# Input products of a recurrent layer by single tokens, and full products by column halves

## The diff under test

The input products `r_x`, `z_x` and `c_x` are made for one token of a tile at a time (`e` is 0 or 1, 64 columns of moving data), with the waits that belong to each token's columns; the r product of the very first token, which no step uses, is left out of the order. The products of the latents, keys, values, mix, second projection and output (but for the last tile's output) go through `halves`. All engine orders but GpSimd's are new; two single fills (matmuls on zeros) are gone. Cut to the core, with two stretches of `PE_ORDER`:

```diff
 PE_ORDER = [
...
-    ("c_x", 0), ("z_x", 0), ("mix", 1), ("r_x", 0), ("r", 1, 0), ("r", 1, 1), ("z", 1), ("h2", 1), ("c_turn", 2),
+    ("fill", 2), ("c_x", 0, 0),
+    ("r_x", 0, 1), ("z_x", 0, 0), ("mix", 1), ("c_x", 0, 1), ("r", 1, 0), ("r", 1, 1), ("z_x", 0, 1), ("h2", 1),
+    ("z", 1), ("c_turn", 2), ...
...
-    ("r", 7, 1), ("z", 7), ("out", 2), ("c", 7, 0), ("c", 7, 1), ("xg_turn", 4), ("r_x", 4), ("z_x", 4), ("r", 8, 0),
-    ("r", 8, 1), ("z", 8), ("c_x", 4), ("c", 8, 0), ("c", 8, 1), ("out", 3), ("r", 9, 0), ("r", 9, 1), ("z", 9),
-    ("c", 9, 0), ("c", 9, 1), ("out", 4, 0), ("out", 4, 1),
+    ("c_x", 3, 1), ("c", 7, 0), ("c", 7, 1), ("xg_turn", 4), ("r_x", 4, 0), ("r", 8, 0), ("r", 8, 1), ("z_x", 4, 0),
+    ("z", 8), ("c_x", 4, 0), ("c", 8, 0), ("c", 8, 1), ("r_x", 4, 1), ("out", 3), ("c_x", 4, 1), ("r", 9, 0),
+    ("r", 9, 1), ("z_x", 4, 1), ("z", 9), ("c", 9, 0), ("c", 9, 1), ("out", 4, 0), ("out", 4, 1),
 ]
...
-                        mm = nc.tensor.matmul(v_bank(j)[:, par * D:(par + 1) * D], both_halves(j, par),
-                                              w_kv[0:KVR, D:2 * D], start=True, stop=True)
+                        mm = halves(v_bank(j)[:, par * D:(par + 1) * D], both_halves(j, par), w_kv[0:KVR, D:2 * D], True,
+                                    True)
...
-                        mm = nc.tensor.matmul(turn_ps[:, 0:D], prod_v[:, j, s, :, :].rearrange("p h d -> p (h d)"),
-                                              ident[:, :], start=(s == 0), stop=(s == n - 1))
+                        mm = halves(turn_ps[:, 0:D], prod_v[:, j, s, :, :].rearrange("p h d -> p (h d)"), ident[:, :],
+                                    s == 0, s == n - 1)
...
                 if stage == "r_x":
+                    e = part[0]
                     pe.wait_ge(s_xgT, j + 1)
...
                     for m in range(KC):
                         if j:
-                            pe.wait_ge(s_rh[m], 2 * j - 1)
-                        halves(r_ps[m][:, 0:2 * B], w_x(RG, m), xgT[:, j, :], True, False)
+                            pe.wait_ge(s_rh[m], 2 * j - 1 + e)
+                        halves(cols(r_ps[m], e), w_x(RG, m), xgT[:, j, e * B:(e + 1) * B], j == 0 or e == 0, False)
                 if stage == "z_x":
+                    e = part[0]
...
-                    if j:
-                        pe.wait_ge(s_hs[0], 2 * j)
-                        pe.wait_ge(s_hs[1], 2 * j)
+                    if j + e:
+                        pe.wait_ge(s_hs[0], 2 * j + e)
+                        pe.wait_ge(s_hs[1], 2 * j + e)
...
                     for m in range(KC):
-                        mm = halves(z_ps[:, 2 * m * B:2 * (m + 1) * B], w_x(ZG, m), xgT[:, j, :], m == 0, j == 0)
-                    if j == 0:
+                        mm = halves(z_cols(m, e), w_x(ZG, m), xgT[:, j, e * B:(e + 1) * B], e == 0 and m == 0,
+                                    j == 0 and e == 0)
+                    if j == 0 and e == 0:
                         mm.then_inc(s_z_ps, 1)
...
-                        mm = nc.tensor.matmul(mm_ps[rows_, 0:D], hs[:, kc, steps, :].rearrange("p s b -> p (s b)"),
-                                              w_o(kc), start=(j < NT - 1 and kc == 0), stop=(kc == KC - 1))
+                        states = hs[:, kc, steps, :].rearrange("p s b -> p (s b)")
+                        if j < NT - 1:
+                            mm = halves(mm_ps[:, 0:D], states, w_o(kc), kc == 0, kc == KC - 1)
+                        else:
+                            mm = nc.tensor.matmul(mm_ps[rows_, 0:D], states, w_o(kc), start=False, stop=(kc == KC - 1))
```

More of the change, by code:

```diff
@@ L81 @@
 PE_ORDER = [
[L82 to L86, removed]
-    ("c_x", 0), ("z_x", 0), ("mix", 1), ("r_x", 0), ("r", 1, 0), ("r", 1, 1), ("z", 1), ("h2", 1), ("c_turn", 2),
[9 rows of a table removed]
+    ("fill", 1), ("x_turn", 0), ("proj", 0, 0), ("affine", 0), ("x_turn", 1), ("prep_lat", 0), ("proj", 1, 0),
+    ("proj", 1, 1), ("h1_turn", 0), ("x_turn", 2), ("lat", 0), ("rope", 0), ("fill", 6), ("proj", 2, 0),
+    ("c_turn", 0), ("h1_turn", 1), ("proj", 2, 1), ("lat", 1), ("v", 0), ("k", 0), ("q", 0), ("fill", 9),
+    ("c_turn", 1), ("fill", 5), ("k", 1), ("q", 1), ("mix", 0), ("k", 2), ("h2", 0), ("q", 2), ("v", 1),
+    ("h1_turn", 2), ("fill", 5), ("lat", 2), ("v", 2), ("fill", 1), ("xg_turn", 0), ("fill", 2), ("c_x", 0, 0),
+    ("r_x", 0, 1), ("z_x", 0, 0), ("mix", 1), ("c_x", 0, 1), ("r", 1, 0), ("r", 1, 1), ("z_x", 0, 1), ("h2", 1),
[11 rows of a table added]
 ]
 ACT_ORDER = [
-    ("xT", 0), ("affine", 0), ("xT", 1), ("prep_k", 0), ("h1T", 0), ("prep_q", 0), ("prep_q", 1), ("rope", 0),
-    ("xT", 2), ("prep_k", 1), ("h1T", 1), ("ckvT", 0), ("cqT", 0), ("v", 0), ("k", 0), ("exp", 0), ("ckvT", 1),
[1 row of a table removed]
+    ("xT", 0), ("affine", 0), ("xT", 1), ("prep_q", 0), ("prep_q", 1), ("h1T", 0), ("prep_k", 0), ("xT", 2),
+    ("rope", 0), ("prep_k", 1), ("cqT", 0), ("h1T", 1), ("ckvT", 0), ("v", 0), ("k", 0), ("exp", 0), ("ckvT", 1),
[1 row of a table added]
     ("tc", 0, 1), ("tz", 0, 0), ("tz", 0, 1), ("onT", 1), ("tr", 1, 0), ("tr", 1, 1), ("exp", 2), ("tz", 1, 0),
[5 rows of a table removed]
[5 rows of a table added]
     ("ot", 1), ("tr", 6, 0), ("tr", 6, 1), ("tz", 6, 0), ("tz", 6, 1), ("tc", 6, 0), ("tc", 6, 1), ("onT", 4),
[1 row of a table removed]
[1 row of a table added]
     ("tr", 8, 0), ("tr", 8, 1), ("tz", 8, 0), ("tz", 8, 1), ("tc", 8, 0), ("tc", 8, 1), ("ot", 3), ("tr", 9, 0),
@@ L116 @@
     ("prep_tok", 0), ("stats_tok", 0), ("h1", 0), ("prep_lat", 0), ("stats_h1", 0), ("stats_tok", 1),
-    ("stats_lat", 0), ("hg", 1), ("cn", 0), ("stats_h1", 1), ("stats_lat", 1), ("stats_tok", 2), ("prod", 0, 0),
+    ("stats_lat", 0), ("hg", 1), ("cn", 0), ("stats_h1", 1), ("stats_tok", 2), ("stats_lat", 1), ("prod", 0, 0),
     ("reduce", 0, 0), ("cn", 1), ("softmax", 0), ("hg", 2), ("pn", 0), ("weigh", 0), ("stats_h1", 2), ("prod", 1, 0),
-    ("reduce", 1, 0), ("softmax", 1), ("h2", 0), ("prod", 2, 0), ("pn", 1), ("xg", 0), ("stats_lat", 2),
+    ("reduce", 1, 0), ("softmax", 1), ("h2", 0), ("pn", 1), ("xg", 0), ("prod", 2, 0), ("stats_lat", 2),
     ("prod", 2, 1), ("reduce", 2, 0), ("reduce", 2, 1), ("move", 0, 0), ("move", 0, 1), ("hs", 0, 0), ("hs", 0, 1),
-    ("cn", 2), ("softmax", 2), ("rh", 1, 0), ("rh", 1, 1), ("h2", 1), ("keep", 1), ("pn", 2), ("xg", 1),
-    ("move", 1, 0), ("move", 1, 1), ("hs", 1, 0), ("hs", 1, 1), ("prod", 3, 0), ("prod", 3, 1), ("reduce", 3, 0),
-    ("reduce", 3, 1), ("keep", 2), ("rh", 2, 0), ("rh", 2, 1), ("softmax", 3), ("h2", 2), ("move", 2, 0),
+    ("cn", 2), ("softmax", 2), ("rh", 1, 0), ("h2", 1), ("rh", 1, 1), ("keep", 1), ("pn", 2), ("xg", 1),
+    ("move", 1, 0), ("hs", 1, 0), ("move", 1, 1), ("hs", 1, 1), ("prod", 3, 0), ("prod", 3, 1), ("reduce", 3, 0),
+    ("reduce", 3, 1), ("rh", 2, 0), ("rh", 2, 1), ("softmax", 3), ("keep", 2), ("h2", 2), ("move", 2, 0),
     ("move", 2, 1), ("hs", 2, 0), ("hs", 2, 1), ("pn", 3), ("xg", 2), ("prod", 4, 0), ("rh", 3, 0), ("rh", 3, 1),
-    ("prod", 4, 1), ("keep", 3), ("prod", 4, 2), ("move", 3, 0), ("move", 3, 1), ("hs", 3, 0), ("hs", 3, 1),
-    ("reduce", 4, 0), ("ob", 0), ("reduce", 4, 1), ("rh", 4, 0), ("reduce", 4, 2), ("rh", 4, 1), ("softmax", 4),
[2 rows of a table removed]
+    ("prod", 4, 1), ("prod", 4, 2), ("keep", 3), ("move", 3, 0), ("move", 3, 1), ("hs", 3, 0), ("hs", 3, 1),
+    ("reduce", 4, 0), ("reduce", 4, 1), ("reduce", 4, 2), ("rh", 4, 0), ("rh", 4, 1), ("softmax", 4), ("h2", 3),
[2 rows of a table added]
     ("rh", 6, 0), ("rh", 6, 1), ("o", 0), ("o", 1), ("keep", 6), ("move", 6, 0), ("move", 6, 1), ("hs", 6, 0),
[2 rows of a table removed]
[2 rows of a table added]
     ("move", 8, 1), ("hs", 8, 0), ("hs", 8, 1), ("ob", 3), ("o", 3), ("rh", 9, 0), ("rh", 9, 1), ("keep", 9),
@@ L854, in _ @@
                     for i in range(a, b):
-                        mm = nc.tensor.matmul(y_ps[:, (i - a) * LAT:(i - a + 1) * LAT], h1T[:, i, :], w_d[:, :],
-                                              start=True, stop=True)
+                        mm = halves(y_ps[:, (i - a) * LAT:(i - a + 1) * LAT], h1T[:, i, :], w_d[:, :], True, True)
                     mm.then_inc(s_lat, 1)
@@ L901, in _ @@
                         dst = k_bank(j)[:, par * HEADS * HD:(par + 1) * HEADS * HD]
-                        mm = nc.tensor.matmul(dst, both_halves(j, par), w_kt[:, 2 * j + par, :], start=True, stop=True)
+                        mm = halves(dst, both_halves(j, par), w_kt[:, 2 * j + par, :], True, True)
                     mm.then_inc(s_k_ps, 1)
@@ L929, in _ @@
                     pe.wait_ge(s_onT, j + 1)
-                    nc.tensor.matmul(y_ps[:, 0:D], onT[:, j, :], w_a[:, WOUT:WOUT + D], start=True, stop=True) \
-                        .then_inc(s_h2_ps, 1)
+                    halves(y_ps[:, 0:D], onT[:, j, :], w_a[:, WOUT:WOUT + D], True, True).then_inc(s_h2_ps, 1)
                     y_free = [(s_h2, j + 1)]
@@ L963, in _ @@
```

(8 more changed lines are left out.)

## The program it belongs to

```python
h = tok(x)                                   # patches, projection, layernorm
h = h + attn(layernorm(h))
x = layernorm(h)
xz = einsum('btd,hd->bth', x, Wuz) + buz     # xr, xc in the same way
def step(h, inp):
    xz_t, xr_t, xc_t = inp
    z = sigmoid(xz_t + h @ Wwz.T + bwz)
    r = sigmoid(xr_t + h @ Wwr.T + bwr)
    c = tanh(xc_t + h * r @ Ww.T + bw)
    return z * h + (1 - z) * c
out = h + sigmoid(einsum('tbh,dh->btd', hs, Wo) + bo)
```

## Baseline

| | before |
|---|---|
| median of three runs | 73.63 us (72.90 to 73.92) |
| the profiled execution's own time | 73.05 us |
| its span | 71.2 us, 2303 instructions |
| TensorE matmul | 63.0 us busy (89%), x795 |
| VectorE | 49.1 us (69%), x211 |
| ScalarE | 32.8 us (46%), x112 |
| GpSimd | 28.6 us (40%), x59 |
| TensorE on the chain that ended last | 71% |
| VectorE on that chain | 12% |
| mean granted TensorE clock | 0.999 |

### Profiler output for the unedited kernel

One profiled execution on the slowest core, in us unless ns is written; L12 is line 12 of the kernel. 1 busy time (PEld: TensorE's weight loads), 2 busy tenths in 40 slices (PEclk: granted clock), 3 DMA queues, 4 the chain that ended last, 5 costly groups with the idle time before them and its releaser, 6 DMA issues.

```text
span 71.2 us, 2303 instructions
## 1 busy us (share of the span) xinstructions
PE 63.0 (89%) x795; PEld 49.4 (69%) x795; DVE 49.1 (69%) x211; ACT 32.8 (46%) x112; POOL 28.6 (40%) x59
## 2 busy tenths in 40 slices
PE   3969999999899998998799999998899996997940
PEld 1356895797468865686597787886789884996720
DVE  4242457538989989888996999977956557157530
ACT  0360609864083343569327275227465445275520
POOL 5101327986942348805930369302599013000000
PEclk9999999999999999999999999999999999999999
DMA  0771995000000000000000000000000020010100
GB/s 4 217 206 15 240 401 188 6 0 0 0 5 9 0 0 0 0 0 5 9 0 0 0 14 0 0 14 0 0 0 9 18 55 0 7 39 0 37 18 19
DMA packets 2012, 2.73 MB, mean 38 GB/s; under 512 B 337, under 2 KB 1617, under 8 KB 2002
## 3 DMA queue, kind: packets, MB, share of 16 engines
q1 hardware_dynamic: 1680, 2.29, 11.1%
q10 hardware_dynamic: 322, 0.31, 1.4%
HBM read 2.27 MB, written 0.33 MB: 37 GB/s over the span
## 4 chain that ended last, share of the span: by engine, by line
PE 71%; DVE 12%; issue 5%; ACT 3%; POOL 3%; DMA 3%; DVEq 0%; POOLq 0%
PE r_ps L790 11%; PE c_ps L790 10%; PE z_ps L790 9%; PE turn_ps L922 7%; PE mm_ps L828 4%; PE r_ps L784 4%; PE mm_ps L1009 3%; PE y_ps L930 3%; PE mm_ps L824 3%; DMA row_b<-rows 3%; DVE xg L725 2%; PE turn_ps L936 2%; PE y_ps L855 2%; PE c_ps L902 2%; PE mm_ps L885 2%
## 5 line engine op out<-in xcount | busy, mean ns | idle before, releaser
L784 PE MATMUL r_ps<-zeros 128*128 128x384 bf16 x36 | 8.5, 365 | 1.2 <-DVE zeros L589 1.2
L452 POOL TENSOR_TENSOR prod_v<-v,pn 128x256 f32<-128x256 f32 (+3 forms) x8 | 7.4, 949 | 2.1 <-DVE pn L707 2.0
L561 ACT ACTIVATE r_ps<-r_ps,gate_b 128x64 f32<-128x64 f32 x18 | 4.4, 285 | 6.9 <-PE r_ps L790 6.7
L473 POOL TENSOR_SCALAR ve<-mv 128x1 f32<-128x1 f32 x5 | 1.0, 191 | 15.7 <-DVE mv L599 15.7
L790 PE MATMUL r_ps<-hs,w_g 128*64 128x64 f32 x144 | 6.3, 226 | 0.9 <-DVE hs L751 0.9
L576 ACT ACTIVATE tc<-c_ps,gate_sum 128x64 f32<-128x64 f32 x20 | 5.2, 310 | 3.1 <-PE c_ps L790 2.9
L568 ACT ACTIVATE z_ps<-z_ps,gate_b 128x64 f32<-128x64 f32 x20 | 5.0, 283 | 3.5 <-PE z_ps L790 3.1
L790 PEld LDWEIGHTS r_ps<-hs,w_g 128*64 128x64 f32 x144 | 5.2, 137 | 2.0 <-issue 1.2
L790 PE MATMUL c_ps<-rh,w_g 128*64 128x64 f32 x144 | 6.1, 226 | 0.1
L784 PEld LDWEIGHTS r_ps<-zeros 128*128 128x128 bf16 x36 | 3.6, 107 | 3.4 <-DVE zeros L589 1.2
L790 PE MATMUL z_ps<-hs,w_g 128*64 128x64 f32 x144 | 5.8, 222 | 0.0
(11 more groups left out here) (135 smaller groups left out, 139.8 us busy)
## 6 DMA issues: line engine op xcount, KB each, us to landing
w_g<-pack_g SPq DMA_DIRECT2D x1, 896.0 KB, 6.3
w_g<-pack_g SPq DMA_DIRECT2D x1, 390.0 KB, 3.8
out<-o SPq DMA_DIRECT2D x10, 32.0 KB, 1.9
x_sb<-x SPq DMA_DIRECT2D x2, 128.0 KB, 2.9
w_kv<-pack_kv SPq DMA_DIRECT2D x1, 182.9 KB, 3.3
w_a<-pack_a ACTq DMA_DIRECT2D x1, 157.0 KB, 3.2
w_a<-pack_a ACTq DMA_DIRECT2D x1, 128.0 KB, 2.2
x_sb<-x SPq DMA_DIRECT2D x1, 96.0 KB, 2.6
```

Of the source, the lines that this page charges most:

```text
L452: nc.gpsimd.tensor_tensor(prod_v[:, j, lo:hi, :, :].rearrange("p s h d -> p (s h) d"), v[:, lo:hi, :].rearrange("p s (h d) -> p (s h) d", ...
L561: nc.scalar.activation(cols(r_ps[m], j), cols(r_ps[m], j), ACT.Tanh, bias=gate_b[:, RG * KC + m:RG * KC + m + 1], scale=0.25) \
L784: nc.tensor.matmul(r_ps[1][:, 2 * B:512], zeros[:, 0:128], zeros[:, 2 * B:512], start=fresh, stop=True, skip_group_check=True)
```

## Measured

Run time went down by 3.6%.

The changed kernel took 70.50 us, the median of six runs (70.10 to 71.04); the kernel before, with runs taken beside it, 73.28 us (six runs, 72.68 to 73.92). The ratio is 0.9644, with a 95% interval of 0.9571 to 0.9718: faster by 3.6%, 2.78 us between the medians.

What follows compares the result with a forecast made beforehand. TensorE was taken to bound the kernel from about 28 us on. About 2.5 us from full stages and 0.5 us from the fifth tile's wait made 3 us; three quarters, 2.2 us, took 73.63 to 71.4 us, range 69.9 to 73.0.

Steps and rivals of the forecast that it cites:

- TensorE bounds the recurrence: From the first input product at about 28 us to the end, TensorE bounds the kernel, with hardly a gap between stages.
- about 0.17 us could be saved in each of some 15 full stages: Mix, second projection, keys, values and output between 28 and 62 us, by halves: about 2.5 us of TensorE time saved.
- a full instruction costs 136 to 160 ns and its two halves about 115: In output and mix, each full instruction takes 136 to 160 ns, against about 115 ns for two halves.
- the r product that took 0.61 us ahead of a full mix: The recurrent r product ahead of the mix took 0.61 us until the full product could start.
- The wait for the fifth tile's input products: Splitting by token takes the second token's r and z, and the z ahead of r, from this wait: 0.5 us.
- three quarters of the saved TensorE time would reach the end: Of 3 us saved, three quarters get through, as VectorE is 80 to 90% busy and recurrence steps have latency: 2.2 us.
- The way to the other side: Products land between state and recurrent r product in several of ten steps, stages no shorter: about 75.2 us; slower given 0.05.

## Afterwards

### Why the prediction was right

The main cause of the gain is the form of the full products, those with 128 columns of weights in one instruction. In the recurrence, from the first input product to the last tile's output, TensorE works with few pauses (busy 36.05 of 38.74 us before), and a stretch of full products between products by column halves (two instructions of 64 columns) cost it about 0.3 us beyond the products themselves: 0.10 to 0.13 us before the first full product could start and about 0.2 us before the first half behind them. By the order of the program 17 stretches there were in another form than column halves, and the change leaves 6, of transposes and query products (64 columns) alone. Busy TensorE fell from 36.05 to 33.09 us, and the recurrence from 38.74 to 36.23 us. With the halves alone, on the old orders, the kernel took 70.93 us beside 73.11; with everything but the halves it took 73.66 us. Between two kernels that differ in the halves alone, both on the new orders and with both tokens' input products made at once, busy TensorE fell from 35.94 to 32.62 us, 0.30 us for each of 11 stretches, and the time from 74.79 to 71.46 us.

The Trainium skill's page "TensorEngine Tiling (Array Packing)", section "Key Properties", states that changing the tiling mode, not just the tile, drains the engine. The rows agree in that the price goes by the change of form: with only the second projection in full form, two full instructions between halves add 0.33 us to their surroundings, and with only the mix in full form four and ten instructions add nearly the same (0.30 and 0.35 us). That a drain is what takes this time no run shows; the first weight load of the other form, for one, is not told apart from it (in the trace of the kernel before a load of 128 columns lasts 191 ns and one of 64 columns 137 ns).

Point by point:

- That TensorE bounds the recurrence was right. The step that about 0.17 us could be saved in each of some 15 full stages, 2.5 us in all, came near as a size and failed as a mechanism: the halves took 3.3 us of busy time away where nothing else changed, and of the whole change's 2.96 us about 0.23 us is the r product of the first token that is no longer made. The prediction said that a full instruction costs 136 to 160 ns and its two halves about 115. The runs show 113 and 110 ns: the products cost the same, and the difference is a fee for each change of form. It had the entry of this fee in hand, as the r product that took 0.61 us ahead of a full mix, and did not price it as such. Two errors met: too many stages at 0.17 us instead of fewer stretches at 0.3 us, so that the sum came near by luck. Neighbouring full stages share one fee, so what counts is stretches and not stages.
- The wait for the fifth tile's input products was put at 0.5 us. From the first input product to the recurrent r product it takes 0.29 us instead of 0.92, so 0.63 us. Of that 0.43 us is the order (the z input product now stands behind r), since with the new orders and both tokens at once the same distance was 0.49 us; the split itself gives 0.20 us.
- The worth of the split beyond the fifth tile was missed. Undone alone it costs 1.0 us (71.46 us against 70.50), not because TensorE works less with it (it is busy 0.47 us more, although one product is left out) but because the second token's products run while the r product would wait for the state: without them TensorE is not busy for 4.75 us of the recurrence, with them for 3.14.
- That three quarters of the saved TensorE time would reach the end was near: in the recurrence 2.51 of 2.96 us did, 85%. The other 0.45 us went, on balance, into waits: those of the r product for the state rose from 0.9 to 1.7 us, and a wait of 0.2 us of the c input product for ScalarE is new, while those of the next tile's transpose for its input fell from 0.9 to 0.2.
- The way to the other side was that the new orders put products between a state and its r product while the halves yield no shorter stages, for a slower kernel. It did not happen, since the stages did get shorter; but the orders are no gain of their own. With nothing changed but the orders and two fills the kernel took 74.79 us, 1.7 us slower than before, TensorE as busy and idle 1.4 us longer. The split gives back 1.1 us of that (73.66 us, the products still full). With the halves the picture is the same: 70.93 us on the old orders, 71.46 on the new, 70.50 with the split. That orders and split together gain anything beyond the halves alone is not clear of the noise (ratios to the kernel before of 0.969, 0.958 to 0.980, and 0.964, 0.957 to 0.972).
- Not foreseen was 0.42 us in the head, where two fills of the old order are gone. No run took the fills out alone, and the profiled executions of five kernels that all lack them begin their recurrence anywhere from 27.09 to 28.28 us, so that the 0.42 us comes from the change is not shown.

The parts were not additive: the halves gain 2.2 us on the old orders, 3.3 us on the new ones and 3.2 us on the new ones with the split.

### What to carry to other kernels

Where some products go by column halves and others use the whole array, look at what each change between the two forms costs: compare the same stage ahead of a half and ahead of a full product, and fit a stage's length against its instruction count; a fixed part that stays for two instructions as for ten is a fee per change. Giving the products one form removed it here; grouping those of the other form should save fees too, which no run tried. Work that can be cut into pieces and has slack was worth cutting here, where the engine waits on a recurrence, even though the pieces cost a little more. Orders tuned for one set of pieces should not be judged or kept without them: here they cost 1.7 us by themselves.

### What was not expected of the hardware

The fee itself: leaving a full product for a half cost about 0.2 us and entering one 0.10 to 0.13 us, whatever the number of products between, while one full instruction of 128 columns (113 ns) and its two halves (2 x 55 ns) cost the same. Halves with 128 moving columns followed one another at 55 ns, halves with 64 moving columns at 29 ns (16 in 0.47 us). Fewer columns alone did not bring this: in the kernel after, transposes of 64 and of 101 columns between which the order alternates, with the same 128 moving columns, start 0.11 us apart.

The early projections ran at two paces. With the mix in full form, the four instructions of the second tile's projection started at 9.16 us and the next stage 0.86 us later; in the kernel after, whose order is the same there, they started at 8.90 us and the next stage 0.51 us later. In both the pace doubled about there, somewhat later with the mix full. This and a first transfer that took 0.26 us longer put the first transpose behind these projections at 11.06 us in place of 10.08, which is nearly all of the 0.99 us by which that execution's recurrence begins later. The granted clock in the records is 1.00 from 9 to 11 us in both, so the records do not show it, and what decides the moment stays open.
